# Macaron block with two mixture-of-experts parts: from two equal chunks to three unequal ones in one expert pipeline

**Trace summary.** One profiled execution on the slowest core, in us unless ns is written; L12 is line 12 of the kernel. 1 busy time (PEld: TensorE's weight loads), 2 busy tenths in 40 slices (PEclk: granted clock), 3 DMA queues, 4 the chain that ended last, 5 costly groups with the idle time before them and its releaser, 6 DMA issues.

```text
span 771.6 us, 12714 instructions
## 1 busy us (share of the span) xinstructions
PE 521.1 (68%) x3164; PEld 444.1 (58%) x3165; DVE 441.3 (57%) x1276; ACT 344.5 (45%) x760; POOL 522.0 (68%) x537
## 2 busy tenths in 40 slices
PE   4358926999879998684308760799988999850000
PEld 3253426999768898454305560699976989750000
DVE  6889223555446778486856782465544767671222
ACT  3444403565535565685307560356553655520000
POOL 3277777777367772577777777767736777277764
PEclk9999977999989999896558955799998999985555
DMA  7993114666346664221111111465635666332221
GB/s 295 395 406 140 51 52 133 203 197 200 135 137 199 191 197 138 65 52 46 45 55 48 52 52 51 133 198 199 199 135 150 204 190 200 131 99 65 65 62 51
DMA packets 54173, 108.27 MB, mean 140 GB/s; under 512 B 12560, under 2 KB 19952, under 8 KB 53232
## 3 DMA queue, kind: packets, MB, share of 16 engines
q1 hardware_dynamic: 37744, 74.13, 28.3%
q0 software_dynamic: 16384, 33.59, 15.3%
HBM read 51.00 MB, written 56.62 MB: 139 GB/s over the span
## 4 chain that ended last, share of the span: by engine, by line
PE 44%; POOL 17%; issue 15%; DVE 14%; DMA 6%; ACT 3%; SPq 0%; POOLq 0%; DVEq 0%; ACTq 0%
PE PS L1157 19%; POOL YG L494 13%; PE PS L1060 10%; PE PS L1166 10%; POOL xs L468 3%; DMA xrow<-xs 3%; DMA YG<-ys,row 2%; PE PS L1256 2%; DVE chosen L711 1%; DVE topi L705 1%; ACT swish L602 1%; DMA ys<-yrow 1%; DVE st L652 1%; DVE top L701 1%; ACT yrow L562 1%
## 5 line engine op out<-in xcount | busy, mean ns | idle before, releaser
L494 POOL DMA_INDIRECT YG<-ys,row x256 | 256.2, 1001 | 138.5 <-issue 133.6
L468 POOL DMA_INDIRECT xs<-U,row x256 | 258.7, 1011 | 103.5 <-issue 99.2
L1157 PE MATMUL PS<-W,xT 128*128 x768 | 189.8, 392 | 0.1
L1157 PEld LDWEIGHTS PS<-W,xT 128*128 128x128 f32 x768 | 142.7, 196 | 19.6 <-issue 2.8
L854 DVE TENSOR_SCALAR glulin<-PS 128x512 f32<-128x512 f32 x96 | 66.3, 691 | 145.2 <-PE PS L1157 144.8
L570 ACT ACTIVATE swish<-glulin 128x512 f32<-128x512 f32 x96 | 60.6, 631 | 141.1 <-DVE glulin L854 141.1
L1166 PEld LDWEIGHTS PS<-W,hidT 128*128 128x128 f32 x768 | 100.0, 192 | 17.5 <-issue 12.8
L1166 PE MATMUL PS<-W,hidT 128*128 x768 | 102.7, 277 | 9.4 <-ACT hidT L566 9.4
L1060 PE MATMUL PS<-ident,xrow 128*128 128x128 f32 x384 | 60.9, 286 | 51.9 <-DMA xrow<-xs 30.7
L558 ACT ACTIVATE xT<-PS 128x512 f32<-128x512 f32 x96 | 56.5, 589 | 59.9 <-PE PS L1060 58.9
L906 DVE SCALAR_TENSOR_TENSOR X<-YG,wtop,X 128x128 f32<-128x128 f32 x144 | 39.1, 343 | 74.0 <-DMA YG<-ys,row 74.0
(11 more groups left out here) (161 smaller groups left out, 642.8 us busy)
## 6 DMA issues: line engine op xcount, KB each, us to landing
xrow<-xs SPq DMA_DIRECT2D x96, 256.0 KB
ys<-yrow SPq DMA_DIRECT2D x96, 256.0 KB
xs<-YG SPq DMA_DIRECT2D x6, 2048.0 KB, 13.6
W<-in_w12T SPq DMA_DIRECT2D x1, 6144.0 KB, 32.7
xs<-U,row POOLq DMA_INDIRECT x256
YG<-ys,row POOLq DMA_INDIRECT x256
out<-X SPq DMA_DIRECT2D x8, 256.0 KB, 2.5
X<-in_x SPq DMA_DIRECT2D x4, 256.0 KB, 3.8
```

Source lines behind the costliest of these rows:

```text
L468: pool.indirect_dma_start(out=xs[c], out_offset=bass.IndirectOffsetOnAxis(ap=row[:, i:i + 1], axis=0), in_=U[:, (c * CT + t) * H:(c * CT + ...
L494: pool.indirect_dma_start(out=YG[:, t * TOPK + k, :], out_offset=None, in_=ys[c], in_offset=bass.IndirectOffsetOnAxis(ap=row[:, i:i + 1], ...
L1157: last = te.matmul(h1, xT[:, s, q * P:(q + 1) * P], W[:, bass.ds(es[q], 2 * H)], start=True, stop=True)
```

**Starting point.**

| what | value |
|---|---|
| time, median of 3 runs | 767.93 us (766.95 to 768.2) |
| profiled execution: its own time, its span | 773.58 us, 771.6 us |
| busy share of the span | PE 68%, GpSimd 68%, VectorE 57%, ScalarE 45% |
| chain that ended last | PE 44%, GpSimd 17%, issue 15%, VectorE 14%, DMA 6% |
| 256 scatters, 256 gathers on GpSimd | 258.7 us and 256.2 us busy |
| idle of GpSimd before the first gather of a chunk | 13.18, 17.03, 13.16, 14.92 us |
| attention on the first chunk (16 tiles), TensorE | 314.0 to 350.2 us |
| router of that chunk, TensorE's first turn to the chunk's slots | 355.8 to 386.1 us |

**Computes.**

```python
def ffn(x):                                   # 32 experts, top 4, F = 128
    t = x * rsqrt(mean(x * x) + EPS) * scale
    vals, idx = top_k(t @ gate_w.T + gate_b, 4)
    w = softmax(vals)                         # combine[token, idx] = w
    h = swiglu(t @ w1[e].T + b1[e])           # for the four experts of a token
    return x + sum_e w_e * (h @ w2[e].T + b2[e])
x = x + 0.5 * ffn(layernorm(x))
x = x + attention(layernorm(x))               # softmax of q and k over features, k^T v per head
x = x + 0.5 * ffn(layernorm(x))
```

**Change tried.** Each part is cut into three chunks, 8, 12 and 12 tiles in the first and 12, 12 and 8 in the second, with 16, 20 and 20 (20, 20, 16) groups: 56 groups a part where there were 48. The three chunks of a part pass through one pipeline of 56 groups, without a drain between; at each seam three steps have another order. The shift of the expert weights on TensorE stands between the routers of the second and third chunk. VectorE adds gathered tiles beside later expert steps, one tile per one and a half steps. `YG` becomes a ring of 16 tiles. GpSimd waits on a step of another engine ahead of each single indirect DMA.

```diff
-NCHUNK = 2
-CT = NTILE // NCHUNK
+PLAN = ((8, 12, 12), (12, 12, 8))
+NCHUNK = len(PLAN[0])
+def tile_groups(n):
+    return -(-(n * TOPK + NE - 1) // (2 * GT)) * 2
+def combine_steps(f, first, tiles):
...
+        half_steps = max(half_steps, 2 * (p.g0 + p.ng + 7))
+        for t in range(p.t0, min(p.stop, tiles)):
+            at[half_steps // 2] = t
+            half_steps += 3
+COMBINE_AT = [combine_steps(0, 32, 16), combine_steps(1, 27, 18)]
...
 # GpSimd
-            def keep_to_experts(f, c, t):
-                wait_count(pool, h1_done, f * NGF + c * NG + 3 * t // 2 - H1_SLACK if 3 * t // 2 > H1_SLACK else 0)
+            def keep_to_experts(f, tenths):
+                k, part = divmod(tenths, 10)
+                g0 = f * NGF
+                if part >= 8:
+                    if k > 0:
+                        pool.wait_ge(h1_done, g0 + k)
+                elif part >= 3:
+                    if k > 2:
+                        pool.wait_ge(hid_turned, g0 + k - 2)
...
+            def keep_to_first_part(i):
+                if i < 12:
+                    return
+                if i < 26:
+                    keep_to_routing(FIRST[1], i - 12, FIRST[1].tiles)
+                elif i < 42:
+                    pool.wait_ge(w_ready, i - 25)
+                elif i < 56:
+                    keep_to_routing(FIRST[2], i - 42, FIRST[2].tiles)
+                elif i < 64:
+                    pool.wait_ge(b2_done, i - 55)
+                else:
+                    keep_to_experts(0, (15 * (i - 60)) // 4)
...
                     for k in range(TOPK):
+                        keep_up(p, True, t, k)
 # TensorE
-            for c in range(NCHUNK):
-                route(c)
+            for p in PART[0][:2]:
+                route(p)
...
+            pe.wait_ge(route_done, 2)
             sweep(pe, 2, NE // 2, 0, shift)
             pe.wait_ge(w_ready, NE // 2)
+            for p in PART[0][2:]:
+                route(p)
...
             add_b2(0)
-                for c in range(NCHUNK):
-                    experts(f, c)
+            experts(0)
+            pe.wait_ge(yrow_ready, NGF)
+            for p in PART[1]:
+                if p.c:
+                    pe.wait_ge(route_done, p.ph)
+                attention(p)
+                route(p)
+            pe.wait_ge(route_done, 2 * NCHUNK)
+            experts(1)
```

More of the change, by code:

```diff
@@ L1 @@
 from contextlib import ExitStack
+from dataclasses import dataclass
 import concourse.bass as bass
@@ L17 @@
 NTILE = NTOK // P
-NCHUNK = 2
-CT = NTILE // NCHUNK
+PLAN = ((8, 12, 12), (12, 12, 8))
+NCHUNK = len(PLAN[0])
+CT = max(max(sizes) for sizes in PLAN)
 NE = 32
@@ L33, with ng, tiles, groups @@
 LIMIT = 7.0
-NPHASE = 2 * NCHUNK
-NRG = CT // GT
 CG = 4
-NCG = CT // CG
 KVW = H + NHEAD
[L39 to L46, removed]
-STORE_LAG = 5
+STORE_LAG = 5
+def tile_groups(n):
+    return -(-(n * TOPK + NE - 1) // (2 * GT)) * 2
+@dataclass(frozen=True)
+class Phase:
+    ph: int
+    f: int
+    c: int
+    t0: int
+    n: int
+    g0: int
+    @property
+    def ng(self):
+        return tile_groups(self.n)
+    @property
+    def tiles(self):
+        return self.f * NTILE + self.t0
+    @property
+    def groups(self):
+        return self.f * NGF + self.g0
+    @property
+    def nq(self):
+        return self.n // GT
+    @property
+    def q0(self):
+        return self.tiles // GT
+    @property
+    def nb(self):
+        return self.n // 2
+    @property
+    def stop(self):
+        return self.t0 + self.n
+    def scalar_tiles(self):
+        return [t for t in range(self.n) if t % GT < GT // 2]
+    def vector_tiles(self):
+        return [t for t in range(self.n) if t % GT >= GT // 2]
+def phases():
+    made = []
+    for f, sizes in enumerate(PLAN):
+        t0 = g0 = 0
+        for c, n in enumerate(sizes):
+            made.append(Phase(len(made), f, c, t0, n, g0))
+            t0 += n
+            g0 += tile_groups(n)
+        assert t0 == NTILE
+    return made
+NGF = sum(tile_groups(n) for n in PLAN[0])
+assert NGF == sum(tile_groups(n) for n in PLAN[1])
+PHASES = phases()
+PART = [[p for p in PHASES if p.f == f] for f in range(2)]
+NG = max(p.ng for p in PHASES)
+ST = NG * GT
+SLOTS = ST * P
+def combine_steps(f, first, tiles):
+    at = {}
+    half_steps = 2 * first
+    for p in PART[f]:
+        half_steps = max(half_steps, 2 * (p.g0 + p.ng + 7))
+        for t in range(p.t0, min(p.stop, tiles)):
+            at[half_steps // 2] = t
+            half_steps += 3
+    assert max(at) <= NGF and len(at) == tiles
+    return at
+COMBINE_AT = [combine_steps(0, 32, 16), combine_steps(1, 27, 18)]
+COMBINED_BESIDE = [len(at) for at in COMBINE_AT]
+LOOP_STOP = [28, 24]
 ALU = mybir.AluOpType
@@ L71, in sweep, with sweep_chunks, seam @@
         (late or body)(k, k % 2, k // 2)
+def sweep_chunks(eng, f, step, tail, steps):
+    for p in PART[f]:
+        for k in range(p.g0, p.g0 + 8):
+            step(k, k % 2, k // 2)
+        assert (p.ng - 8) % steps == 0
+        with eng.Fori(0, (p.ng - 8) // steps) as i:
+            for j in range(steps):
+                k = p.g0 + 8 + j
+                step(i * steps + k, k % 2, i * (steps // 2) + k // 2)
+    for k in range(NGF, NGF + tail):
+        step(k, k % 2, k // 2)
 def live(k, lag, n):
     return not isinstance(k, int) or 0 <= k - lag < n
+def seam(f, k):
+    return [k - p.g0 for p in PART[f][1:] if isinstance(k, int) and 0 <= k - p.g0 < 3]
 def wait_count(eng, sem, count):
@@ L309, in _, with load_x, fill @@
         def _(sp):
[L310 to L313, removed]
+            first = PHASES[0].n
+            def load_x(t0, stop, sem):
+                sp.dma_start(X[:, t0 * H:stop * H].rearrange("p (t h) -> p t h", h=H), x_v[:, t0:stop]).then_inc(sem, 16)
+            def fill(c):
+                for z in range(NZ):
+                    sp.dma_start(xs[c].rearrange("(z p a) h -> z p (a h)", z=NZ, p=P)[z], zero)\
+                        .then_inc(filled[c], 16)
+            for g in range(PHASES[0].nq):
+                load_x(g * GT, (g + 1) * GT, x_loaded[g])
             sp.dma_start(scale_col[:], nscale).then_inc(router_loaded, 16)
@@ L316, in _ @@
             sp.dma_start(gb_f[:], gate_b.partition_broadcast(96)).then_inc(router_loaded, 16)
+            load_x(first, NTILE, x_rest_loaded)
             for r in range(3):
@@ L344, in _, with load @@
                     .then_inc(b1_spread, 16)
+            for c in range(2, NCHUNK):
+                fill(c)
             def experts(f):
-                def load(c, k, r):
-                    wait_count(sp, x_turned, k + (f * NGF + c * NG - 1))
-                    sp.dma_start(xrow[:, r, :], xs_v[c][bass.ds(k, 1)].rearrange("g p n -> (g p) n"))\
+                def load(p, k, r):
+                    wait_count(sp, x_turned, k + (p.groups - 1))
+                    sp.dma_start(xrow[:, r, :], xs_v[p.c][bass.ds(k, 1)].rearrange("g p n -> (g p) n"))\
@@ L358, in experts @@
                 lead = STORE_LAG + 1
-                for c in range(NCHUNK):
-                    sp.wait_ge(scattered[c], 16 * PAIRS * (f + 1))
+                last = None
+                for p in PART[f]:
+                    if last:
+                        for k in range(last.ng - STORE_LAG, last.ng - STORE_LAG + 2):
+                            store(last, k, k % 2)
+                    sp.wait_ge(scattered[p.ph], 16 * p.n * TOPK)
                     for k in range(lead):
-                        load(c, k, k % 2)
+                        load(p, k, k % 2)
@@ L363, in experts @@
                         if k >= STORE_LAG:
-                            store(c, k - STORE_LAG, (k - STORE_LAG) % 2)
-                    with sp.Fori(0, (NG - lead) // 2) as i:
+                            store(p, k - STORE_LAG, (k - STORE_LAG) % 2)
+                        elif last and k >= 2:
+                            store(last, last.ng + k - STORE_LAG, (last.ng + k - STORE_LAG) % 2)
+                    with sp.Fori(0, (p.ng - lead) // 2) as i:
                         for r in range(2):
-                            load(c, i * 2 + (lead + r), r)
-                            store(c, i * 2 + (lead + r - STORE_LAG), (r + STORE_LAG) % 2)
@@ L369, in experts @@
-                    for k in range(NG - STORE_LAG, NG):
-                        store(c, k, k % 2)
+                            load(p, i * 2 + (lead + r), r)
+                            store(p, i * 2 + (lead + r - STORE_LAG), (r + STORE_LAG) % 2)
+                    last = p
+                for k in range(last.ng - STORE_LAG, last.ng):
+                    store(last, k, k % 2)
             for f in range(2):
                 experts(f)
[L374 to L381, removed]
@@ L382, in _ @@
-            sp.wait_ge(out_stored, 16 * NCHUNK * NCG)
+            for g in range(NTILE // CG):
+                sp.wait_ge(b2_added, NB2 + (g + 1) * CG // GT)
+                sp.wait_ge(combined, NTILE * TOPK + CG * TOPK * (g + 1))
```

(233 more changed lines are left out.)

457 lines of the change are left out of this document (216 added, 241 removed).

**Outcome.** The edit cost 4.2% of the run time.

The changed kernel takes 799.39 us (median of 8 runs, 797.16 to 803.7) against 767.3 us before: 1.0422 times as long, 95% interval 1.0396 to 1.0448. It is slower by 32 us where 14 us faster was forecast.

What follows compares the result with a forecast made beforehand. Bound by alternating chains, TensorE's expert steps and GpSimd's serial indirect DMAs; start 115, attention about 325, second experts about 491, plus 267 us, gave span 758 and kernel about 754 us; no range, slower case 775 us.

Steps and rivals of the forecast that it cites:

- 8 more groups, 28 us, and loses a drain and refill of about 18 us: 10 us longer: First experts' pipeline: added groups cost 28 us, the lost drain and refill saves about 18 us, so 10 us longer.
- the drain and refill: Join between chunks in the first experts' pipeline: claimed to fall away, saving about 18 us.
- The second experts: From their start at about 491 us to the end of the span: claimed 267 us, against 285 us before.
- the gathers: Last chunk's gathers on GpSimd: claimed 40 to 43 us for 32, instead of 87 us for 64.
- The start: Start of the first experts: claimed at 115 us, 6 to 7 us earlier, with 32 scatters sufficing instead of 64.
- Attention and routing between the parts: Three rounds between first and second experts: claimed about 165 us, from about 325 to about 491 us.
- The sum: Whole span: claimed to end at 758 us, 13.6 us less than 771.6 us.
- The added groups: First experts' pipeline: 8 more groups claimed to add 28 us.
- The waits of GpSimd: Waits ahead of GpSimd's indirect DMAs: claimed to follow the experts at 1.31 us per DMA and cost little.
- The forecast's way to slower: VectorE's tile additions stretch expert steps, or late routing holds GpSimd: second experts near 510 us, kernel 775 us; no chance given.

**Why the prediction was wrong.**

The main cause of the outcome is the seams between chunks, the places where the one pipeline passes from a chunk to the next. With the loads and the three steps of each seam put back into the steady order, and nothing else changed, the kernel took 760.9 us: 38.5 us less than the changed kernel, and 6 us less than the kernel before. Without that loss the change would have been a gain, though a small one: 0.8%, less than half of the 13.6 us forecast.

**The failed step: "8 more groups, 28 us, and loses a drain and refill of about 18 us: 10 us longer".** The forecast took the three chunks for one pipeline without a stop. Each seam, however, stores two old groups before it loads the first new one, and orders three steps so that the second product comes before the turn and the first product. Around the first seam five steps of TensorE take 28.4 us instead of 17.5, a loss of 10.9 us; the four seams lose 40.6 us together. Where one join with a drain was removed from each part, two seams came in; the first experts took 223.7 us, against 187.1 before and 201.0 with steady seams. The kernel and the description of the change had both orders; the forecast's sum gave the seams no price.

A smaller error stands in the same step: the drain and refill that fall away cost 12.2 us and not 18. TensorE's timeline of the kernel before shows first products in the gap, where the chain lists none from 203.33 to 224.57 us:

```profile
200.11 1.89 PE L1157 MATMUL PS<-W,xT 128*128 x8
...
216.87 2.60 PE L1157 MATMUL PS<-W,xT 128*128 x8
...
233.27 1.89 PE L1157 MATMUL PS<-W,xT 128*128 x8
```

From 200.11 to 233.27 us there are six steps, 33.2 us instead of 20.9. So the 187.1 us of before, 27.9 us for eight groups, 12.2 us saved and 20.7 us for two seams make 223.5 us, and 223.7 us were seen; without the seams they make 202.8 us, and 201.0 us were seen.

**How a seam costs.** Two halves. With only the loads put ahead of the stores the kernel took 779.2 us, 20 us less than changed; the other 18 us, by difference, are the special order of the engines, which was not tried alone. The loads wait behind stores, which wait for the copy of a group that is four steps back; TensorE has then nothing to turn for 1.5 us at the first seam, and the clock granted to it falls (0.82 in the mean over 29 us of this seam, 1.00 in the same stretch with the loads first). The first product after the gap takes 3.27 us on the chain, the next 2.53, against 1.73 in the steady step. The Trainium skill, "TensorE: Matmul & The Clock Gate", "What's actually happening", says that the array drops from 2.4 to 1.2 GHz when it has been idle; the trace agrees in the size of the step, with 3.27 us being 1.9 times 1.73, though TensorE had waited only 1.50 and 1.32 us at a time.

**The second experts.** The forecast gave 267 us from their start to the end; the changed kernel took 287.1 us, and with steady seams 267.6 us. So the gathers were priced rightly, 41.2 us for the last 32. They begin late because the stores before them do: the second chunk's gather began 173 us after the start of these experts, where 160 us was forecast and 153 us was seen with steady seams.

**The start.** Forecast at 115 us, seen at 130.8 us: a term mis-sized by 16 us, and about 9 us later than before. The term is the third routing between the weight shift and the b2 addition, which moved the addition's first turn from 89.3 to 116.2 us. The shift began at 60.5 us, when a copy of the biases that took 16.3 us had landed (before: 65.5 us); the third routing lasted to 104.5 us, TensorE then waited 9.5 us for a tile of VectorE, and the b2 addition ended at 130 us. Routing the third chunk first brought the experts forward by 5.8 us only, and the kernel took 794.9 against 799.4 us, in runs that overlap. What would bring the rest back was not tried.

**Attention and routing between the parts.** Forecast at 166 us (325 to 491 us), seen at 159.0 us, against 177.5 us before: right in its direction, 7 us better than sized. As forecast, routing holds the second experts now: its last product on TensorE stands at 512.90 us, the first turn at 513.48 us.

**The sum.** With the start 15.8 us over, the first experts 13.7 over, this stage 7 under and the second experts 20.1 over, the span comes out 42.6 us above the 758 us of the forecast, which is the 800.6 us seen. The 13.7 us flatter the forecast, whose own terms do not add up: a start 6.5 us earlier and experts 10 us longer put attention 3.5 us later than before, and it wrote 12 us. About 8.5 us there have no term. It is luck, then, that the span with steady seams, 757.7 us, meets the 758 us: the start was 14 us over, the first experts 9 us and the stage between 6 us under.

**The added groups.** That 16 more groups lie fully on the path was right as far as shown: another 16 of them added 57.0 us, or 3.56 each, in one run. This is the larger gross cost; the forecast had it, and what the change gives back (the joins, the stage between the parts, the shorter last gather) outweighs it by 6 us once the seams run steadily.

**The waits of GpSimd.** Right that they cost little: without all of them the kernel took 797.5 us, with them 799.4 us. The forecast's way to slower named VectorE's added tiles and late routing, with the second experts near 510 us. They did start at 513.5 us, but by another mechanism: the added tiles show no stretch, since the steps beside them still take 3.49 us, and routing took less time than forecast; with steady seams the same experts started at 490.1 us.

**What to carry to other kernels.**

A loop merged over chunks is one pipeline only if the steps at the border keep the order of all others on every queue. Look there first for a load that has moved behind a store of results: it ties the start of the next chunk to the end of the last. Here it also forces the special order of the engines, as the program reads (in the usual order ScalarE would wait for the new rows before it makes the copy that the store ahead of them waits for), and that order costs about as much again. Finer chunks with padding are to be priced in groups times the step, plus each border, before counting what they overlap. The price of a border is read from the starts of one instruction on its engine's own timeline; the chain leaves out those that nobody waited for.

**What the runs showed of the hardware that was not expected.**

A short gap can cost more than its length. At the first seam TensorE waits a few microseconds (1.50 us for the load, then 1.32 and 2.16 us for copies), and the granted clock falls to 0.71 in the mean over the 8.3 us from the slow first product on, a part of them at 1.2 and a part at 2.4 GHz. With the loads first the engine still waits 1.32 and 2.16 us there, but the clock stayed at 1.00. The five steps then take 22.4 us instead of 28.4: of the 6.0 us between them 1.5 us are waiting, and the other 4.5 us, an estimate by difference, are instructions that took longer at the lower clock. So at this seam the late load costs more by the clock than by the wait. The late load is not the only way there: at the second seam of the kernel with the loads first, behind waits of 1.34 and 2.07 us, the granted clock was 0.62 over 3 us and a first product took 3.13 us where the timeline gives 1.89 us elsewhere. Why the clock fell at this seam and not at the other three of that kernel is not shown.
